# Convolution taps from the PSUM bank, and time-step products moved behind them

### What is the reference?

```python
xn = _layernorm(x)
proj = einsum('btd,pd->btp', xn, W_in)          # z | x_conv | B | C | dt
xc = silu(causal depthwise conv of x_conv, 4 taps)
dt = clip(softplus(dt_raw + dt_bias), 1e-4, 0.5)
decay[i, j] = exp(sum of -exp(A_log) * dt over j < t <= i)   # per head, i >= j
y = chunked scan of (C B^T * decay) (xc * dt), with a carried state
s = (rmsnorm(y) * silu(z)) @ W_out.T
h = silu(einsum('td,edf->etf', xn, W_up)); yr = einsum('etf,efd->etd', h, W_down)
g = silu(silu(xn @ Ws_up) @ Ws_down + sum over the 8 best experts of w_e * yr_e)
out = x + s * g
```

### Which lines change?

`xraw`, the SBUF copy of the projection with its three leading zeros, is gone. ScalarE's first tap reads the bank and takes the newest weight, k = K-1, over the whole width; VectorE's three further taps read the bank too, and add to `xc` from column `back` on. So the conv banks are free only after the last tap. The products "cum" and "between" move from slots 2 to 4 to slots 5 to 8, the decays from slot 6 to 8, the first transposes from 7 to 8, and the taps' slots change. The spread tiles are four instead of two, so that none waits for a product of its own batch.

```diff
@@ -114,7 +114,6 @@
         btd = sb("btd", [P, J, BTD])
-        xraw = sb("xraw", [P, G, T + K - 1])
         xc = sb("xc", [P, G, T])
@@ -123,7 +122,7 @@
         da_hi, da_lo = sb("da_hi", [P, J, H], F32R), sb("da_lo", [P, J, H], F32R)
-        spread_hi, spread_lo = sb("spread_hi", [P, 2, H, P], F32R), sb("spread_lo", [P, 2, H, P], F32R)
+        spread_hi, spread_lo = sb("spread_hi", [P, J, H, P], F32R), sb("spread_lo", [P, J, H, P], F32R)
         grown = sb("grown", [P, 2, J, H])
@@ -170,15 +169,15 @@
-        SLOT = {"conv": [1, 1], "bc": [2], "cum": [2], "between": [2, 3, 4, 4], "xct": [7, 10, 14, 19],
-                "score": [7, 10, 14, 19], "y": [12, 15, 19, 22], "delta": [12, 15, 19], "ygt": [17, 19, 22, 25],
+        SLOT = {"conv": [1, 1], "bc": [2], "cum": [5], "between": [6, 6, 7, 8], "xct": [8, 10, 14, 19],
+                "score": [8, 10, 14, 19], "y": [12, 15, 19, 22], "delta": [12, 15, 19], "ygt": [17, 19, 22, 25],
                 "outp": [19, 22, 24, 30], "xnt": [15], "tok": [20, 21, 21, 23], "cwt": [33]}
         DOWN_SLOT = [2, 3, 4, 4, 5, 6, 8, 9, 11, 12, 12, 13, 15, 16, 16, 18, 19, 20, 20, 20, 24, 24, 24, 25, 26,
                      27, 30, 31, 31, 32, 33, 35, 35]
-        WHEN = {"taps": [2, 3, 4, 4, 3, 5], "xc": [5, 7], "spread": [0, 1, 3, 4], "decay": [6], "stats": [12],
+        WHEN = {"taps": [2, 2, 3, 4, 4, 5], "xc": [5, 7], "spread": [0, 1, 3, 4], "decay": [8], "stats": [12],
                 "xn": [15], "xl": [16], "dt": [24], "dt_exp": [25], "dt_rest": [32], "route": [24, 25],
@@ -211,13 +210,14 @@
             before, i = FILLS[n]
+            reader, i = (tap_done[i], K - 2) if before == "conv" else (readers[before], i)
             apart_by = turn + (FILLS[n] in ENTER) - ((name, k) in ENTER)
             assert apart_by >= -1
             if apart_by < 0:
-                readers[before].wait_previous(pe, b, i)
+                reader.wait_previous(pe, b, i)
             else:
-                readers[before].wait(pe, b + apart_by if apart_by else b, i)
+                reader.wait(pe, b + apart_by if apart_by else b, i)
@@ -235,7 +235,6 @@
         sz_ready, btd_ready = signal("silu_z_ready", J), signal("btd_ready", J)
-        xraw_ready = signal("xraw_ready", G)
         bt_ready, ct_ready = signal("bt_ready", 1), signal("ct_ready", 1)
@@ -256,7 +255,7 @@
-        readers = {"xnt": xl_ready, "tok": btd_ready, "conv": xraw_ready, "bc": ct_ready, "cum": grown_ready,
+        readers = {"xnt": xl_ready, "tok": btd_ready, "bc": ct_ready, "cum": grown_ready,
                    "between": decay_ready, "cwt": cw_kept, "xct": xdt_ready, "score": smask_ready, "y": y_ready,
@@ -446,11 +445,10 @@
             pool.memset(minus_half[:, :], -0.5).then_inc(s_const, 1)
-            pool.memset(xraw[:, :, 0:K - 1], 0.0).then_inc(s_const, 1)
             pool.memset(bt[:, :], 0.0).then_inc(s_const, 1)
             pool.memset(ct[:, :], 0.0).then_inc(s_const, 1)
             pool.memset(state[:, :, :], 0.0).then_inc(s_const, 1)
-            pool.wait_ge(s_const, 8)
+            pool.wait_ge(s_const, 7)
             pool.affine_select(out=ident[:, :], in_=ident[:, :], compare_op=ALU.not_equal, fill=1.0, base=0,
@@ -480,9 +478,9 @@
                         da_step.wait(pool, b)
-                        after(filled["between"], pool, b, j - 2) if j >= 2 else filled["between"].wait_previous(pool, b)
+                        filled["between"].wait_previous(pool, b, j)
                         for part, spread in ((da_hi, spread_hi), (da_lo, spread_lo)):
-                            pool.tensor_tensor(spread[:, j % 2, :, :], upper[:, :].unsqueeze(1).to_broadcast([P, H, P]),
+                            pool.tensor_tensor(spread[:, j, :, :], upper[:, :].unsqueeze(1).to_broadcast([P, H, P]),
                                                part[:, j, :].bitcast(F32).unsqueeze(2).to_broadcast([P, H, P]), ALU.mult)\
@@ -600,12 +598,8 @@
                     filled["conv"].wait(act, b, g)
-                    tap_done[g].wait_previous(act, b)
-                    act.activation(xraw[:, g, K - 1:], bank_of("conv", g)[:, :], ACT.Copy).then_inc(xraw_ready.sem, 1)
-
-                    xraw_ready.wait(act, b, g)
                     filled["xct"].wait_previous(act, b)
-                    act.activation(xc[:, g, :], xraw[:, g, 0:T], ACT.Identity, scale=conv_sb[:, g, 0:1])\
+                    act.activation(xc[:, g, :], bank_of("conv", g)[:, :], ACT.Identity, scale=conv_sb[:, g, K - 1:K])\
                         .then_inc(tap0_done.sem, 1)
@@ -843,10 +837,11 @@
-                    for k in range(1, K):
-                        yield WHEN["taps"][(K - 1) * g + k - 1]
-                        tap_done[g].wait(dve, b, k - 2) if k > 1 else tap0_done.wait(dve, b, g)
-                        dve.scalar_tensor_tensor(xc[:, g, :], xraw[:, g, k:k + T], conv_sb[:, g, k:k + 1], xc[:, g, :],
+                    for back in range(1, K):
+                        yield WHEN["taps"][(K - 1) * g + back - 1]
+                        tap_done[g].wait(dve, b, back - 2) if back > 1 else tap0_done.wait(dve, b, g)
+                        dve.scalar_tensor_tensor(xc[:, g, back:], bank_of("conv", g)[:, 0:T - back],
+                                                 conv_sb[:, g, K - 1 - back:K - back], xc[:, g, back:],
                                                  ALU.mult, ALU.add).then_inc(tap_done[g].sem, 1)
@@ -1046,8 +1041,8 @@
                     o = bank_of("between", j)[:, :]
-                    pe.matmul(o, later[:, :], spread_lo[:, j % 2, :, :].rearrange("p h t -> p (h t)"), start=True, stop=False)
-                    pe.matmul(o, later[:, :], spread_hi[:, j % 2, :, :].rearrange("p h t -> p (h t)"), start=False, stop=True)\
+                    pe.matmul(o, later[:, :], spread_lo[:, j, :, :].rearrange("p h t -> p (h t)"), start=True, stop=False)
+                    pe.matmul(o, later[:, :], spread_hi[:, j, :, :].rearrange("p h t -> p (h t)"), start=False, stop=True)\
                         .then_inc(filled["between"].sem, 1)
                 def chunk_inputs(j):
```

More of the change, by code:

```diff
@@ L295, in apart @@
             eng.sem_inc(s_passed, 1)
-        CONSTANTS = 10
+        CONSTANTS = 9
         SPLIT_SLOT = [17, 18, 21, 25, 28, 27, 29, 32]
@@ L556, in _ @@
         def _(act):
-            for s in (xh_ready, sz_ready, btd_ready, xraw_ready, bt_ready, ct_ready, xc_ready, tap0_done, dt_exp,
+            for s in (xh_ready, sz_ready, btd_ready, bt_ready, ct_ready, xc_ready, tap0_done, dt_exp,
                       grown_ready, decay_ready, affexp_ready, cw_kept, ss_ready, ygt_ready,
```

### Where does the old version spend its time?

One profiled execution on the slowest core, in us unless ns is written; L12 is line 12 of the kernel. 1 busy time (PEld: TensorE's weight loads), 2 busy tenths in 40 slices (PEclk: granted clock), 3 DMA queues, 4 the chain that ended last, 5 costly groups with the idle time before them and its releaser, 6 DMA issues.

```text
span 683.6 us, 10562 instructions
## 1 busy us (share of the span) xinstructions
PE 609.6 (89%) x2872; PEld 487.3 (71%) x2872; DVE 557.7 (82%) x1128; ACT 440.8 (64%) x839; POOL 412.1 (60%) x397
## 2 busy tenths in 40 slices
PE   0268999899997999979998899979999799998996
PEld 0256887678875888758876788758887588766885
DVE  5878969979688878979699896897878896897753
ACT  1848557865667648675577756676476755777544
POOL 8257655855548665467466655396554774666573
PEclk9779999989999999989999999989999999998999
DMA  5300100001000010000000010000100000010000
GB/s 206 108 0 1 32 1 1 16 0 32 1 1 16 0 32 1 16 0 15 18 1 17 0 32 2 1 15 2 31 1 18 14 1 2 0 32 0 2 1 15
DMA packets 14680, 11.78 MB, mean 17 GB/s; under 512 B 992, under 2 KB 13472, under 8 KB 14624
## 3 DMA queue, kind: packets, MB, share of 16 engines
q1 hardware_dynamic: 13968, 10.88, 5.1%
q10 hardware_dynamic: 656, 0.24, 0.2%
HBM read 9.02 MB, written 2.10 MB: 16 GB/s over the span
## 4 chain that ended last, share of the span: by engine, by line
PE 40%; POOL 27%; issue 25%; DVE 5%; ACT 2%; POOLq 0%; ACTq 0%; DVEq 0%
POOL pl L359 13%; PE bank L992 8%; PE bank L993 8%; PE bank L994 8%; POOL spread_hi L485 5%; PE bank L1131 5%; POOL spread_lo L485 5%; PE bank L1095 3%; POOL yg L520 1%; DVE x_tok L737 1%; PE bank L1099 1%; PE bank L1104 1%; PE bank L1063 1%; PE bank L1058 1%; PE bank L1049 1%
## 5 line engine op out<-in xcount | busy, mean ns | idle before, releaser
L928 DVE TENSOR_TENSOR prod<-hid,bank 128x512 f32<-128x512 f32 x256 | 172.4, 675 | 51.8 <-ACT hid L665 42.0
L359 POOL TENSOR_TENSOR pl<-prod,ph 128x512 fp32r<-128x512 f32 x112 | 149.8, 1346 | 86.9 <-ACT ph L674 77.4
L665 ACT ACTIVATE hid<-bank 128x512 f32<-128x512 f32 x256 | 151.7, 597 | 35.8 <-PE bank L994 34.0
L674 ACT ACTIVATE ph<-prod 128x512 fp32r<-128x512 f32 x224 | 140.5, 630 | 40.9 <-DVE prod L928 22.0
L359 DVE TENSOR_TENSOR pl<-prod,ph 128x512 fp32r<-128x512 f32 (+1 forms) x152 | 131.2, 867 | 3.1 <-ACT ph L674 1.5
L992 PE MATMUL bank<-pl,dn_hi 128*128 128x512 f32 (+1 forms) x264 | 108.2, 410 | 21.5 <-POOL pl L359 16.5
L992 PE MATMUL bank<-xl,up_hi 128*128 128x512 f32 (+1 forms) x264 | 116.1, 440 | 0.1
L994 PE MATMUL bank<-xh,up_hi 128*128 128x512 f32 (+1 forms) x264 | 107.1, 406 | 0.0
L993 PE MATMUL bank<-xh,up_lo 128*128 128x512 f32 (+1 forms) x264 | 106.6, 404 | 0.0
L993 PE MATMUL bank<-ph,dn_lo 128*128 128x512 f32 (+1 forms) x264 | 105.0, 398 | 0.0
L1131 PE MATMUL bank<-CW,stair 128*128 128x512 f32 x256 | 104.2, 412 | 0.8
(11 more groups left out here) (150 smaller groups left out, 1038.1 us busy)
## 6 DMA issues: line engine op xcount, KB each, us to landing
x_tok<-x SPq DMA_DIRECT2D x8, 256.0 KB, 3.0
x_res<-x SPq DMA_DIRECT2D x8, 256.0 KB, 3.3
out<-S SPq DMA_DIRECT2D x8, 256.0 KB, 2.3
decay<-w_up SPq DMA_DIRECT2D x2, 512.0 KB, 8.0
decay<-w_down SPq DMA_DIRECT2D x2, 512.0 KB, 5.0
xc<-w_up SPq DMA_DIRECT2D x1, 512.0 KB, 9.5
hid<-w_up SPq DMA_DIRECT2D x1, 512.0 KB, 10.1
prod<-w_down SPq DMA_DIRECT2D x1, 512.0 KB, 10.8
```

Source lines behind the costliest of these rows:

```text
L359: eng.tensor_tensor(pl[0:n, p % DEPTH, :], prod[0:n, p % DEPTH, :], ph[0:n, p % DEPTH, :].bitcast(F32), ALU.subtract).then_inc(low_ready[l ...
L665: act.activation(hid[:, p % HIDS, :], bank[U_BANK[p % len(U_BANK)]][:, :], ACT.Silu).then_inc(u_read.sem, 1)
L674: act.activation(ph[0:n, p % DEPTH, :], prod[0:n, p % DEPTH, :], ACT.Copy).then_inc(high_ready["act"].sem, 1)
L928: dve.tensor_tensor(prod[:, p % DEPTH, :], hid[:, p % HIDS, :], bank[C_BANK[p % len(C_BANK)]][:, :], ALU.mult)\
```

### How long did it take before?

| | |
|---|---|
| median of 3 runs | 685.78 us (685.16 to 686.75) |
| the profiled execution | 685.4 us, its span 683.6 us |
| TensorE busy | 609.6 us, 89% |
| VectorE busy | 557.7 us, 82% |
| ScalarE busy | 440.8 us, 64% |
| GpSimd busy | 412.1 us, 60% |
| mean granted clock of TensorE | 0.959 |
| chain of waits that ended last | TensorE 40%, GpSimd 27%, issue 25%, VectorE 5%, ScalarE 2% |

### What was expected?

TensorE was taken to set the pace, with at most 6 us a batch to win. GpSimd's chain minus 2.5, clock minus 1, new waiting plus 2.7 gave about minus 0.8 us a batch, minus 6 over eight: 680 us, range 664 to 695.

### Did it help?

Change in run time: +2.1%.

The changed kernel took 699.86 us (median of 4 runs, 698.79 to 701.71) against 685.86 us before; the ratio is 1.0206, with a 95% interval of 1.018 to 1.0232. It is slower by 14 us. The prediction had 680 us.

The account below looks back on a forecast made before the run.

Parts of the forecast that it names:

- what the taps are worth: VectorE's taps: reading a bank shortens them from 1328 ns towards 675 ns, some 4 us of VectorE a batch.
- the new wait: Decays in slot 8 hold ScalarE about 5 us without hidden tiles; TensorE, two tiles ahead, waits 2 to 3 us more.
- GpSimd's chain minus 2.5: Batch start: eight spreads and two low parts, 14.7 us, shrink 2 to 3 us with most taps out of SBUF.
- clock minus 1: Batch start: shorter TensorE waits save 1 us of the estimated 2.5 us a batch lost to low-clock products.
- strongest counter-case: Clock falls as before, decays' stall comes in full: plus 1 us or more a batch, 694 us; chance of slower 0.33.

### Why was the prediction wrong?

Four terms are used below. The block of decays is ScalarE's work on the time-step products: a table load, the exponentials, a table load back. A hidden tile is the silu of an up product (`hid`); TensorE makes up products two tiles ahead of it at most. A low part is the `pl` of a down product. The head of a batch runs from the transposes that close the batch before to its first product "y"; there are seven, and the first batch has none.

**The cause.** The kernel is slower because the move of the time-step products and decays to slots 5 to 8 exposed ScalarE's block of decays. In the block ScalarE makes no hidden tile; it lasts 6.3 us, 2.6 of them table loads, and TensorE runs dry for 2.15 us in every batch. With another function of the loaded table in place of the exponential, which takes the two loads out and gives other decays, the changed kernel took 682.74 instead of 699.86 us: 17.1 us less, more than the whole loss of 14. In most heads the wait shrank by 1.4 us and the products at the low clock behind it went. The same edit to the kernel before gave 685.47 instead of 686.69 us, for there the block, 7.6 us long, lay beside waits of TensorE for GpSimd (2.24 and 1.50 us), and nobody paid for it. Without the loads in either kernel the change loses nothing.

**Right: what the taps are worth.** The prediction had them shrink from 1328 ns towards 675; they took 740. It had GpSimd's spreads go faster beside taps that read a bank, and its chain of eight spreads and two low parts shrink by 2 to 3 us from 14.7; it went from 14.7 us to 12.0 (292.71 to 304.74). GpSimd in the changed kernel:

```profile
294.17 1.48 POOL L483 TENSOR_TENSOR spread_lo<-upper,da_lo 128x512 fp32r<-128x512 f32 x1
295.61 1.04 POOL L483 TENSOR_TENSOR spread_hi<-upper,da_hi 128x512 fp32r<-128x512 f32 x1
296.61 1.04 POOL L483 TENSOR_TENSOR spread_lo<-upper,da_lo 128x512 fp32r<-128x512 f32 x1
297.61 1.49 POOL L483 TENSOR_TENSOR spread_hi<-upper,da_hi 128x512 fp32r<-128x512 f32 x1
```

VectorE's work beside them; only the two subtractions (`pl`) have two inputs in SBUF:

```profile
293.83 0.93 DVE L358 TENSOR_TENSOR pl<-prod,ph 128x512 fp32r<-128x512 f32 x1
294.68 1.52 DVE L843 SCALAR_TENSOR_TENSOR xc<-bank,conv_sb,xc 128x511 f32<-128x511 f32 x2
296.11 0.68 DVE L923 TENSOR_TENSOR prod<-hid,bank 128x512 f32<-128x512 f32 x1
296.71 1.49 DVE L358 TENSOR_TENSOR pl<-prod,ph 128x512 fp32r<-128x512 f32 x1
298.12 0.73 DVE L843 SCALAR_TENSOR_TENSOR xc<-bank,conv_sb,xc 128x509 f32<-128x509 f32 x1
```

The spread at 295.61 runs beside taps and a weighting that read a bank, and takes 1.04 us. The one at 296.61 takes 1.04 us as well, though a subtraction starts 0.1 us after it; there the subtraction is the loser, with 1.49 us where it takes 0.68 alone. The spread at 297.61 starts while that subtraction runs, and takes 1.49 us. So of two operations that meet, the later one lost time, and the earlier one none. The Trainium skill, SBUF — State Buffer, "SBUF: two separate sides", says that VectorE contends with a reading GpSimd when both its inputs lie in SBUF, and that whichever starts first holds the ports for its whole instruction while the other fully blocks. This trace agrees on which operations meet and on who loses. The loser lost a little less than the other had left to run: the subtraction 0.81 us of 0.94, the spread 0.45 of 0.59.

With the new places and four spread tiles, but with taps that still read the SBUF copy, the kernel took 721.61 us. Reading the bank was thus worth 21.75 us, although the kernel with the copy also began about 5 us earlier through a smaller stair tile.

**Right: the new wait was seen and sized.** The prediction said that the decays would hold ScalarE for about 5 us and TensorE would wait 2 to 3 us. It was 6.3 us and 2.15 us, in all eight batches. The Trainium skill, ScalarE activation tables: per-element evaluation and per-set limits, "What a function is on this engine", puts functions of two sets one load of 1283 ns apart; the trace agrees, with 1283 ns for each. What the loads cost the kernel, 17.1 us in one and 1.2 us in the other, hangs on what stands beside them.

**Wrong: the first term of the sum, "GpSimd's chain minus 2.5".** The shorter chain was taken as a gain of TensorE in full. The chain did shrink by 2.7 us, but TensorE's waits for GpSimd went from 2.24 + 1.50 = 3.74 us to 0.79 + 1.53 = 2.32 us, a gain of 1.4. Counted from the start of the head, the first of the two waits (low part 3) ended 1.8 us sooner. The second ended only 1.3 us sooner, for it is now a wait for low part 4, which GpSimd makes behind the last spread for which TensorE waited before. And TensorE came to it 1.3 us sooner itself, so that this wait did not shrink at all. The prediction named both, but took neither off the 2.5; the 1.3 us it wrote at low part 3, where TensorE came only 0.3 us sooner.

**Nearly right: the second term, "clock minus 1".** After the changed kernel's wait of 2.15 us products again start 0.43 instead of 0.23 us apart. Over the seven heads of the profiled executions 59 products did so before and 34 after; their excess over 0.23 us is 1.65 and 0.96 us a head, a gain of 0.7. In two of the seven heads of the changed kernel no product did, and these are 1.4 us shorter. In the others the drop of the granted clock moved to another place. Two stretches of the changed kernel, ahead of the wait and from the wait on (length, busy time of PE, PEld, DVE, ACT, POOL, then the clock, DMA share and GB/s):

```profile
305.00:312.80 7.80, 7.80 (x37) 6.15 (x37) 2.18 (x4) 4.34 (x8) 1.29 (x1) 1.00 0.01 2
312.80:318.80 6.00, 3.85 (x11) 2.94 (x10) 3.63 (x7) 4.96 (x8) 1.77 (x2) 0.72 0.00 0
```

At the full level of 2.4 GHz (1.00) before the wait, the mean is 0.72 from it on: products at the lower level, 1.2 GHz, and after them again at the full one.

**Left out: small waits.** They were put at nothing. A wait of 0.36 us for a product of VectorE is new. Gaps too short to be listed as waits (starts more than 0.245 us apart, at the full clock) add up to 1.1 us a head before and 1.7 after. And from start to start a wait costs TensorE some 0.17 us more than its idle time says, with four waits instead of two about 0.4 us. The sum of the prediction and what the seven heads gave on average, in us:

| | predicted | measured |
|---|---|---|
| waits for GpSimd | -2.5 | -1.4 |
| products at the low clock | -1 | -0.7 |
| wait for a hidden tile | +2.7 | +2.15 |
| wait for VectorE | 0 | +0.4 |
| small gaps and starts behind waits | 0 | +1.0 |
| sum (predicted for a batch, measured for a head) | -0.8 | +1.45 |

The heads' own lengths, 31.84 us before and 33.29 after on average, give the same 1.45. Seven heads make 10.2 us.

**The first batch was taken like the others.** It lost 4.0 us up to its first "y" instead of winning 0.8. GpSimd's low part made TensorE wait only 0.86 us there before the change, and 1.36 after it, so the faster chain won nothing. Two short waits for ScalarE (0.50 and 0.73 us) went, the new wait came in full, again 2.15 us, and nine products ran at the low clock where two had, 1.4 us more.

The prediction named this outcome as its strongest counter-case: the decays' stall in full and 1 us or more a batch lost, 694 us. That is the mechanism, but it was put at less than it cost, and its ground, a clock that falls as before, was not what tipped the sum.

**What stays open.** How much of the 42 us that the new places cost with taps from the copy (721.61 against 679.62 us with the old places, both with four spread tiles and half the stair tile) belongs to the taps' places was not measured. The taps from the bank were not tried with the products at their old places. Read from the program, not run: they can't stand there, for TensorE's product in slot 2 would wait for the last tap in VectorE's slot 5, which comes behind work that TensorE issues later. So the late places are the price of taps that hold their banks. Whether another order of banks would keep the old places was not tried.

### What carries over to other kernels?

A block on an in-order engine costs what stands beside it, not what it lasts: before it is moved, look at which other wait it shares its time with, and how many tiles its consumer is ahead. When two waits that overlapped are pulled apart, both are paid, and the saving made on one has to be larger than the other. A saving on the engine that is waited for counts only as far as the waiter doesn't come sooner itself. Where a block must move, see when its inputs are ready: with ScalarE entering it two slots earlier, and its products up to two slots earlier, it became 3.8 us longer, for the products still came behind a wait of TensorE, and the kernel won nothing (704.46 against 699.86 us, and the intervals of the two ratios overlap).

### What did the runs show of the hardware?

An operation of VectorE with two inputs in SBUF and one of GpSimd slow each other, and the later one pays: a tap from SBUF took 1.52 us beside a spread and 0.75 us alone, a spread 1.49 and 1.04 us; with one input in a bank, tap and spread kept 0.74 and 1.03 us side by side. Switching ScalarE's table took the 1283 ns of the load and no more: the high part before the load ended 0.02 us ahead of it (308.11 and 308.13), and the next activation began 0.02 us behind its end. The granted clock was higher in the slower kernel (0.985 against 0.959), so a mean clock is no measure of the time. And building the stair tile on GpSimd, far ahead of any product of the experts, is on the path of the start: half the tile made the first spread start 5.0 us earlier.
